# Two edge walks: ten target-group numbers of a chunk read by one load instruction

### What is the reference?

```python
def gat_conv(x, W, a_src, a_dst, bias, src, dst, heads, out_ch, concat):
    h = (x @ W).reshape(n, heads, out_ch)
    al_s = jnp.einsum('nhc,hc->nh', h, a_src)
    al_d = jnp.einsum('nhc,hc->nh', h, a_dst)
    logits = jax.nn.leaky_relu(al_s[src] + al_d[dst], NEG_SLOPE)
    m = jax.lax.stop_gradient(jax.ops.segment_max(logits, dst, num_segments=n))
    e = jnp.exp(logits - m[dst])
    denom = jax.ops.segment_sum(e, dst, num_segments=n)
    alpha = e / denom[dst]
    msg = h[src] * alpha[:, :, None]
    out = jax.ops.segment_sum(msg, dst, num_segments=n)
    ...
h = gat_conv(x, W1, a_src1, a_dst1, b1, src, dst, 4, 128, concat=True)
h = jnp.where(h >= 0, h, prelu_w * h)
z = gat_conv(h, W2, a_src2, a_dst2, b2, src, dst, 1, 256, concat=False)
```

### What was edited?

Both engines read the ten numbers of a chunk with one call that returns ten registers. TensorE does so where its ten loads stood, VectorE directly ahead of the first add of a chunk instead of one load ahead of each of ten adds. A row of `win` is padded from 10 to 12 numbers in SBUF; the DMA fills ten as before.

```diff
+    WROW = -(-CS // 4) * 4
...
-        win = m.sb("win", [1, IS, CS], I32)
+        win = m.sb("win", [1, IS, WROW], I32)
...
+        def windows_of(engine, r):
+
+            return nc.values_load_multi_w_load_instructions(win[0:1, r % IS, 0:CS], engines=[engine], min_val=0, max_val=NW - 1)[1]
...
-                    sp.dma_start(win[:, r % IS, :], d["windows"].unsqueeze(0)[:, bass.ds(c * CS, CS)]).then_inc(tables_in[r % IS], 16)
+                    sp.dma_start(win[:, r % IS, 0:CS], d["windows"].unsqueeze(0)[:, bass.ds(c * CS, CS)]).then_inc(tables_in[r % IS], 16)
...
                 def spread_targets(n, i, r):
                     pe.wait_ge(tables_in[r % IS], tables_of(i, r))
                     pe.sem_inc(part_seen, 1)
-                    at = [pe.value_load(win[0:1, r % IS, s:s + 1], min_val=0, max_val=NW - 1) for s in range(CS)]
+                    at = windows_of(mybir.EngineType.PE, r)
...
-                def add(c, i, r, s):
+                def add(c, i, r, s, w):
                     b = (r * CS + s) % PBUF
-                    w = dve.value_load(win[0:1, r % IS, s:s + 1], min_val=0, max_val=NW - 1)
                     dve.wait_ge(multiplied, c * CS + s + 1 + AHEAD)
                     dve.wait_ge(added, c * CS + s + PBUF)
                     to = acc[:, w, :, :]
...
                     scale(c, i, r, 1)
-                    add(c, i, r, 0)
+                    at = windows_of(mybir.EngineType.DVE, r)
+                    add(c, i, r, 0, at[0])
...
-                    add(c, i, r, 9)
+                    add(c, i, r, 9, at[9])
```

More of the change, by code:

```diff
@@ L1117, in chunk @@
                     scale(c, i, r, 2)
-                    add(c, i, r, 1)
+                    add(c, i, r, 1, at[1])
                     if n:
                         scan_tiles(*n)
-                    add(c, i, r, 2)
+                    add(c, i, r, 2, at[2])
                     if n:
@@ L1124, in chunk @@
                     hits(c, i, r, 3)
-                    add(c, i, r, 3)
+                    add(c, i, r, 3, at[3])
                     if n:
@@ L1129, in chunk @@
                     hits(c, i, r, 4)
-                    add(c, i, r, 4)
+                    add(c, i, r, 4, at[4])
                     scale(c, i, r, 4)
@@ L1133, in chunk @@
                         gaps(*n)
-                    add(c, i, r, 5)
+                    add(c, i, r, 5, at[5])
                     if n:
                         ratios(*n)
-                    add(c, i, r, 6)
+                    add(c, i, r, 6, at[6])
                     if later:
@@ L1141, in chunk @@
                         hits(*n, 0)
-                    add(c, i, r, 7)
+                    add(c, i, r, 7, at[7])
                     if n:
                         scale(*n, 0)
-                    add(c, i, r, 8)
-                    add(c, i, r, 9)
+                    add(c, i, r, 8, at[8])
+                    add(c, i, r, 9, at[9])
                 hits_turned(0, 0, 0)
```

### What did one profiled run look like?

The page is one execution under the profiler, slowest core; times in us unless marked ns, Lnnn a source line. Parts: engine busy times, 40 slices in busy tenths (PEclk is TensorE's granted clock), DMA queues, the critical chain, the costliest instruction groups (busy, mean ns, idle before and its releaser), DMA issues. The chain is left out here.

```text
span 6710.4 us, 96622 instructions
## 1 busy us (share of the span) xinstructions
PE 4598.5 (69%) x20635; PEld 3358.6 (50%) x20636; DVE 3402.2 (51%) x8809; ACT 2688.1 (40%) x8513; POOL 3657.6 (55%) x3839
## 2 busy tenths in 40 slices
PE   5846888788887888866556566666665430999990
PEld 3434666666666666654334444444444330666660
DVE  5455666666666666666444444444444450222222
ACT  2316666666666666643333333333333220222220
POOL 2316666666666666621777777777777405100005
PEclk9977888888888888887667676666666655999995
DMA  2137777777777777753444444444444322311105
GB/s 82 45 97 219 215 213 217 214 217 214 214 214 214 217 214 214 215 182 107 131 135 131 136 132 135 131 135 130 135 131 135 107 83 104 114 33 33 33 30 155
DMA packets 432670, 975.44 MB, mean 145 GB/s; under 512 B 143387, under 2 KB 221816, under 8 KB 431950
## 3 DMA queue, kind: packets, MB, share of 16 engines
q0 software_dynamic: 234384, 745.96, 39.5%
q1 hardware_dynamic: 188802, 215.37, 10.0%
q10 hardware_dynamic: 9020, 8.92, 0.4%
HBM read 885.45 MB, written 84.55 MB: 145 GB/s over the span
## 5 line engine op out<-in xcount | busy, mean ns | idle before, releaser
L871 POOL DMA_INDIRECT walk_ring<-s_h,walk_index x3320 | 3262.3, 983 | 1514.7 <-issue 906.6
L959 PE MATMUL walk_pM<-walk_ring,walk_hit 128*128 128x262 f32 (+1 forms) x9960 | 2887.2, 444 | 128.7 <-DVE acc L1106 75.0
L959 PEld LDWEIGHTS walk_pM<-walk_ring,walk_hit 128*128 128x128 f32 x9960 | 2078.7, 219 | 577.3 <-DVE acc L1106 188.3
L896 ACT ACTIVATE walk_ring<-walk_ring 128x128 f32<-128x128 f32 (+1 forms) x6640 | 2134.1, 414 | 5.4
L1106 DVE TENSOR_TENSOR acc<-walk_pM,acc 128x520 f32 (+1 forms) x1494 | 836.4, 560 | 561.6 <-PE walk_pM L959 425.7
L886 ACT ACTIVATE walk_ring<-walk_gap 128x40 f32<-128x40 f32 (+1 forms) x249 | 53.6, 255 | 2356.4 <-DVE walk_gap L1067 2356.4
L920 PE MATMUL walk_pC<-walk_target,walk_hitT 128*128 x3320 | 234.1, 183 | 932.7 <-issue 882.7
L920 PEld LDWEIGHTS walk_pC<-walk_target,walk_hitT 128*128 128x128 bf16 x3320 | 209.1, 110 | 1010.7 <-issue 999.9
L1072 DVE TENSOR_TENSOR walk_hit<-walk_pK,walk_meta 128x512 f32<-128x512 f32 x830 | 560.9, 676 | 0.5 <-issue 0.5
L1017 DVE TENSOR_REDUCE walk_dt<-walk_pC 128x160 f32<-128x480 f32 (+1 forms) x166 | 78.0, 470 | 822.2 <-PE walk_pC L920 822.2
L1751 ACT ACTIVATE expert_hT<-expert_pG,expert_b 128x128 f32<-128x128 f32 x840 | 228.0, 382 | 580.7 <-PE expert_pG L1814 580.6
(11 more groups left out here) (290 smaller groups left out, 3758.4 us busy)
## 6 DMA issues: line engine op xcount, KB each, us to landing
walk_hitT<-s_places SPq DMA_DIRECT2D x166, 640.0 KB, 5.8
walk_ring<-s_h,walk_index POOLq DMA_INDIRECT x3320
expert_w<-in_fw_dram POOLq DMA_DIRECT2D x16, 1024.0 KB, 7.7
s_xs<-finish_zero POOLq DMA_DIRECT2D x30, 448.0 KB, 18.3
expert_xin<-s_xs SPq DMA_DIRECT2D x105, 128.0 KB, 2.0
s_ys<-expert_out POOLq DMA_DIRECT2D x105, 128.0 KB, 2.0
walk_resets<-s_resets SPq DMA_DIRECT2D x415, 20.0 KB
s_h<-node_h_out SPq DMA_DIRECT2D x7, 1056.0 KB, 4.2
```

Source lines behind the costliest of these rows:

```text
L871: pool.indirect_dma_start(ring[:, r % RS, t, :], None, table, bass.IndirectOffsetOnAxis(ap=index[:, r % TS, t:t + 1], axis=0)).then_inc(ro ...
L896: last = nc.scalar.activation(row, row, ACT.Copy, scale=ring[:, r % RS, t, at + FH:at + FH + 1])
L959: last = nc.tensor.matmul(pM[:, b, a, 0:WIDE], hit[:, (r * CGROUPS + g) % HBUF, t % GROUP, :], ring[:, r % RS, t, a * HALF_ROW:a * HALF_RO ...
```

### What were the times without the change?

| | before |
|---|---|
| time, median of 3 runs (lowest to highest) | 6713.66 us (6704.22 to 6714.78) |
| the profiled execution: its time, its span | 6712.06 us, 6710.4 us |
| PE (TensorE matmul) busy | 4598.5 us, 69% |
| DVE (VectorE) busy | 3402.2 us, 51% |
| ACT (ScalarE) busy | 2688.1 us, 40% |
| POOL (GpSimd) busy | 3657.6 us, 55% |
| DMA_INDIRECT of the walks, L871 | 3320 of 983 ns, 3262.3 us busy |
| granted TensorE clock, share of full speed | 0.798 |

### What did the forecast say?

GpSimd's gathers bound the second walk; in the first, GpSimd's waits for TensorE, at most about 260 us, could shrink. A likeliest gain of 130 us, between 185 and 40, gave 6585 us, range 6500 to 6690.

### Faster or slower?

Change in run time: +2.8%.

| | before | after |
|---|---|---|
| time, median | 6707.94 us (8 runs, 6701.19 to 6714.78) | 6895.59 us (8 runs, 6888.57 to 6904.92) |
| ratio | | 1.028, 95% interval 1.0268 to 1.0291 |
| first walk, first to last gather | 496.6 to 2890.3 us, 2393.7 us | 495.4 to 3038.4 us, 2543.0 us |
| second walk, first to last gather | 3154.9 to 5296.6 us, 2141.7 us | 3305.9 to 5473.2 us, 2167.3 us |

A forecast was written before the change was run, and what follows sets the result against it.

The forecast's parts named there:

- group 1 ends before GpSimd needs it: First walk: one TensorE load, estimated at about 1 us, removes the cause of GpSimd's 4.04 us wait for ring rows.
- 0.9 us of waiting a chunk stays: First walk, before group 2: 7.2 us to the next gather against five gather slots, 6.3 us; 2.2 us a chunk gained.
- The steps around it: First walk, after the 3.9 us landing: about 0.5 us for L1023 and turn, 2.0 for eight products, 0.8 to next gather.
- If group 2 runs at the slower rate: First walk: TensorE idles about 3 us before the turn; slow group 2 then costs 1.75 us, leaving about 40 us gain.
- a gain of 130 us between 185 and 40: First walk: likeliest gain, put between full gain of about 185 us and about 40 us with group 2 slow.
- the 2.0 us of the sum: First walk, group 2: time taken for its eight products within the 7.2 us from last gather to next gather.
- the same sum: First walk: landing 3.9, L1023 and turn 0.5, products 2.0, next gather 0.8, making 7.2 us against 6.3 us of gathers.
- 185 us for full rate: First walk: full gain, 2.2 us a chunk times 83 chunks, if group 2 does not run at the slower rate.
- a middle between two cases: First walk: 130 us of gain, between about 185 us (full gain) and about 40 us (group 2 slow).
- The loads saved on VectorE: VectorE: saved loads, such as the 0.87 us gap ahead of an L1106, only shorten waits the gathers cover.
- The strongest way to slower: VectorE, ahead of first add: one load costs as much as ten, 2 us more a chunk, 6880 us; slower given 0.06.
- The second walk gets next to nothing: Second walk: only gathers count, one each 1.26 us; GpSimd waits for TensorE only 15.9 us in 1000, so almost no gain.

### Why the forecast gain became a loss

The forecast was 6585 us, 2% faster; the measured time is 6895.59 us, 2.8% slower.

**The main cause.** TensorE reads the ten target-group numbers of a chunk ahead of its target products. The end of these products lets two things start: TensorE's next group, and SyncE's 640 KB copy that refills `hitT` for a later chunk. With the shorter load the copy starts on average 0.8 us before the last gather of the next chunk's rows instead of 2.4 us after it. In the first walk this gather then lands 6.3 us after its start instead of 4.0 us, because the copy takes the DMA engines that the rows need: in the chunk looked at by queue, the copy's packets fill them to 85.5% for 1.5 us, the gathers' to 1.6%, and then both move together. TensorE works its list in order and needs these rows for a transpose of the next chunk's terms (the turn) before it may run the products of group 2, and only the end of group 2 frees the ring places for which GpSimd waits. The proof is one wait: with the copy held back until the rows had landed, the changed kernel went from 6895.59 to 6705.79 us and the landing back to 3.8 us, while the same wait in the kernel before left its time the same (0.9996 times).

**The second cause.** While TensorE stands for the rows, its granted clock falls to 0.50, and the eight products of group 2 run at that level, 3.64 us instead of 2.32 us before. In the kernel before, it was group 1 that ran slowly, 3.70 us on average behind the ten loads; it now takes 2.70 us. With products whose result nothing reads put into the idle time, the clock stayed at 1.00 and the changed kernel became 95 us faster (6895.59 to 6800.33), or 101 us with the copy held back (6705.79 to 6604.68).

**TensorE stands 4.95 us in its ten loads; with one load, group 1 ends before GpSimd needs it.** Right. The idle time ahead of the target products fell from a mean of 4.99 to 2.08 us, and GpSimd's long wait moved from group 1 to group 2. The load was guessed at about 1 us; the idle time that stayed is about 2 us.

**The next chunk's last rows reach VectorE 3.9 us after their gather, so 0.9 us of waiting a chunk stays.** This is the step that failed. The number was read from one chunk of the kernel before and carried over as if it belonged to the gather. It belonged to a chunk in which the copy of `hitT`'s data started 3.05 us after the gather; after the change the copy starts 0.8 us before it, and 6.33 us pass instead of 3.9. The steps around it hold: 6.33 us to the landing, 0.5 to the turn, 0.3 for the turn, 3.6 for group 2 and 0.8 to the next gather make 11.6 us, rounded; less five gathers at 1.26 us, 6.3 us, this leaves 5.3 us, and GpSimd waited 5.32 us a chunk.

**If group 2 runs at the slower rate, 1.75 us more is lost a chunk, and about 40 us of gain stays.** The condition came true at nearly the price given, but the forecast counted it only in part, by taking a gain of 130 us between 185 and 40. TensorE stood 5 us on average, the granted clock fell to 0.50, and the eight products took 3.64 us against the 2.0 us of the sum. With the copy held back, the same sum with 3.8 us to the landing and 3.6 us for the products gives 2.7 us of waiting a chunk; 2.96 us was measured, against 3.17 us before. The first walk of that kernel was 29 us shorter than before, near the 40 us, and the second walk took 25 us of it back, so that no gain was left. With the copy held back and TensorE kept busy, group 2 took 2.0 us and the kernel 6604.68 us. Its first walk was 131 us shorter than before, where the forecast had 185 us for full rate. So most of the forecast gain is there, behind two things that the shorter load sets off; that this kernel's time is near the 6585 us forecast is partly luck, as that number was a middle between two cases. The Trainium skill, "TensorE: Matmul & The Clock Gate", Part 1, says that the idle state is the half clock and activity releases it; the two levels and both kernels with the added products agree.

**The loads saved on VectorE only shorten waits that the gathers cover.** Nearly right for the first walk: with VectorE's load alone the whole kernel took 1.0023 times as long as before, and its first walk 10 us more. There the copy came 1 us earlier, and in 22 of 79 chunks it delayed the landing to 6.4 us.

**The strongest way to slower: the one load costs as much as ten, and VectorE takes it all, 6880 us.** The time came true by luck, the reason did not. VectorE's idle time ahead of the first add of a chunk is 2.3 us on average in the first walk, but it then waits for rows for 5.9 us. With TensorE's load alone changed, and VectorE untouched, the kernel still took 6854.59 us.

**The second walk gets next to nothing.** Off by 26 us. The sum took its gathers as 1.26 us each, but 775 in 1000 us are 1.29 us each: some gathers take longer on GpSimd than the plain 0.953 us, and the change made these costlier. Their time above 0.953 us is 0.94 us a chunk instead of 0.63 us, and 0.3 us times 83 is 25 us. In the trace after, the long gather is the one that meets VectorE's bfloat16 comparison of `hitT`:

```profile
4023.50 1.48 DVE L1017 TENSOR_TENSOR walk_hitT<-walk_hitT,walk_part_id 128x2560 bf16<-128x2560 bf16 x1
4023.90 1.91 POOL L876 DMA_INDIRECT walk_ring<-s_h,walk_index  x1 [0.30 <-PE walk_pM L964]
```

From 3900 to 4900 us, 36 gathers took 1.8 us or more after and 17 before; all 36 overlap a comparison. The Trainium skill, "SBUF — State Buffer", section "SBUF: two separate sides", says that a VectorE operation with two inputs in SBUF and a GpSimd operation that reads SBUF need the same port pair, and that the one that starts first keeps it to its end while the other stands. The overlap agrees: this comparison reads two SBUF tensors, the gather reads its indices from SBUF, and it ends 0.83 us after the comparison. What a meeting costs depends on when the comparison starts: 0.2 us after the start of a gather it costs 0.3 us, 1.1 us after it 1.2 us. In the kernel before, the 83 comparisons start anywhere between 0.0 and 1.2 us after a gather's start; with both loads changed, 82 of them start 0.7 us or more after it. Either half of the change alone left the second walk at 2142 and 2138 us, all kernels with both halves took 2162 to 2167 us. Why only both halves together shift the comparison there was not tried and stays open.

### What carries over to other kernels?

A wait that goes away also releases whatever else hung on the same semaphore. Before counting a saving, list every transfer that the earlier signal will start, and see what is landing at that moment: a landing time read from the trace belongs to the traffic around it, not to the transfer. And where the saving leaves TensorE waiting for data, look up the granted clock behind such a wait, and price the products behind it at the lower level if the trace shows it, as it did here.

### What did the runs show of the hardware?

**A gather's landing depends on where a large copy starts.** From the start of a chunk's last gather to VectorE's use of the rows, by the start of the 640 KB copy, over the chunks 3 to 81 in which VectorE waited for the rows:

| copy starts, us from the last gather (rounded) | first walk (270 KB a gather) | second walk (135 KB a gather) |
|---|---|---|
| -6 to -4 | | 2.82 us (after, 79 chunks) |
| -2 | | 4.03 us (before, 5) |
| -1 | 6.34 us (after, 78) | 4.69 us (before, 27) |
| 0 | 6.21 us (TensorE's load alone, 44) | 4.88 us (before, 14) |
| +1 | 6.38 us (TensorE's load alone, 35) | 4.75 us (before, 30) |
| +2 | 4.01 us (before, 37) | 2.83 us (before, 3) |
| +4 | 3.79 us (copy held back, 73) | |

A copy that starts within about 1 us of the gather costs it 2.3 us in the first walk and 1.9 us in the second; 2 us later, or 4 us earlier in the second walk, it costs nearly nothing. The sizes are 128 rows of 528 and of 264 numbers of 4 bytes. The Trainium skill, "DMA: Bandwidth & Descriptors", section "Queues, rings and completion order", says that each DMA engine takes turns between the queues that have work, packet by packet. By that a gather that was issued earlier would have no precedence over a copy in another queue, and the table agrees: the copy that starts 1 us after the gather delays it as much as one that starts 1 us before.

**The two do not share evenly at first.** Over the same 70 chunks of the first walk after, the gathers moved on average 113 KB in half a microsecond in the 4 us that end 1 us after the copy's start. From 1.5 to 3 us after it they moved 14 KB and the copy 105 KB; from 3 to 6 us they moved 113 KB and the copy 50 KB. The kernel before shows the same standstill (17 KB against 106 KB). A gather whose packets are through before the copy's begin, over 1 us after the copy's start, would escape the standstill; this fits the small price of a copy that starts 2.4 us after the gather. Why the gathers stand still was not tried.

**One load that fills ten registers is not ten times cheaper.** TensorE's idle time ahead of the target products was 4.99 us with ten loads and 2.08 us with one in the first walk, 5.80 and 3.30 us in the second. VectorE's idle time ahead of the first add of a chunk, nothing before, was 2.3 us on average in the first walk and 3.1 us in the second. The idle times hold the load and whatever else the engine's sequencer did there.
